# A drain instruction raises TensorE's two semaphores in the attention-terms stage of a GNN kernel

### Which function is being tuned?

```python
h = (x @ W).reshape(n, HEADS, -1)
al_src = (h * a_src).sum(-1)
al_dst = (h * a_dst).sum(-1)
e = jax.nn.leaky_relu(al_src[src] + al_dst[dst], 0.2)
m = jax.ops.segment_max(e, dst, num_segments=n)
ex = jnp.exp(e - m[dst])
den = jax.ops.segment_sum(ex, dst, num_segments=n)
alpha = ex / jnp.maximum(den[dst], 1e-16)
out = jax.ops.segment_sum(alpha[:, :, None] * h[src], dst, num_segments=n)
```

### What was edited?

The last lookup matmul and the spread matmul carry no semaphore increment any more. After each a drain instruction of TensorE follows, and the drain increments the same semaphore (`looked`, `spread`) by one. The waits of the other engines are the same, and so are all matmuls and their order.

```diff
                 for k in range(QU):
                     for n in range(3):
-                        last = nc.tensor.matmul(ps[q % 2][:, k, 0:2 * NT], low_hot[:, q % 2, k * P:(k + 1) * P],
-                                                parts[:, n].rearrange("p k j -> p (k j)"), start=(n == 0), stop=(n == 2))
-                last.then_inc(looked[q], 1)
+                        nc.tensor.matmul(ps[q % 2][:, k, 0:2 * NT], low_hot[:, q % 2, k * P:(k + 1) * P],
+                                         parts[:, n].rearrange("p k j -> p (k j)"), start=(n == 0), stop=(n == 2))
+                pe.drain().then_inc(looked[q], 1)
 
             def spread_keys(it, first):
                 for q in range(AQ):
                     pe.wait_ge(keys_in[q], 16 * (it + 1))
                     if q >= 2 or not first:
                         pe.wait_ge(*bank_before(low_ready, it, q))
-                    nc.tensor.matmul(ps_low[q % 2][:], m.spread_one[:], keys[:, q], start=True, stop=True).then_inc(spread[q], 1)
+                    nc.tensor.matmul(ps_low[q % 2][:], m.spread_one[:], keys[:, q], start=True, stop=True)
+                    pe.drain().then_inc(spread[q], 1)
                     if q >= 1:
                         look_up(it, q - 1, first)
                     elif not first:
```

### What does the profiler show before the change?

One profiled execution on the slowest core, in us unless ns is written; L12 is line 12 of the kernel. 1 busy time (PEld: TensorE's weight loads), 2 busy tenths in 40 slices (PEclk: granted clock), 3 DMA queues, 4 the chain that ended last, 5 costly groups with the idle time before them and its releaser, 6 DMA issues. The chain is left out here.

```text
span 11291.9 us, 135050 instructions
## 1 busy us (share of the span) xinstructions
PE 5780.6 (51%) x30105; PEld 4841.3 (43%) x30105; DVE 4723.1 (42%) x16306; ACT 1133.8 (10%) x2570; POOL 6814.7 (60%) x7484
## 2 busy tenths in 40 slices
PE   5555333334555544291777764344355556963333
PEld 4555323334554422161777733333244445833332
DVE  6666333333444401185666623333311213833334
ACT  0000000000000001180000000000122223820000
POOL 5666666665666654507666646666566665836665
PEclk6666555556666666555999975555666667975555
DMA  2111121112333311001666621111356655531111
GB/s 77 45 45 45 24 58 46 46 46 76 90 90 90 88 36 48 1 7 49 186 186 186 185 90 46 46 45 46 70 154 158 159 153 143 159 112 46 46 46 47
DMA packets 666146, 935.82 MB, mean 83 GB/s; under 512 B 276164, under 2 KB 445164, under 8 KB 665500
## 3 DMA queue, kind: packets, MB, share of 16 engines
q0 software_dynamic: 271328, 605.65, 20.2%
q1 hardware_dynamic: 295136, 324.43, 9.4%
q10 hardware_dynamic: 99548, 4.42, 0.7%
HBM read 790.93 MB, written 143.03 MB: 83 GB/s over the span
## 5 line engine op out<-in xcount | busy, mean ns | idle before, releaser
L556 PE MATMUL sage_windows<-sage_hot,sage_message 128*128 128x128 f32 x4992 | 1082.9, 394 | 1345.2 <-DVE sage_hot L388 595.5
L556 PE MATMUL block_windows<-block_hot,block_message 128*128 128x128 f32 x3328 | 943.1, 417 | 1292.2 <-DVE third_acc L476 429.6
L556 PEld LDWEIGHTS sage_windows<-sage_hot,sage_message 128*128 128x128 f32 x4992 | 972.9, 293 | 1455.5 <-issue 805.3
L556 PEld LDWEIGHTS block_windows<-block_hot,block_message 128*128 128x128 f32 x3328 | 762.0, 300 | 1419.7 <-issue 805.4
L1988 POOL DMA_INDIRECT eh_message<-t_q,all_position x880 | 833.2, 947 | 521.4 <-issue 243.4
L374 POOL DMA_INDIRECT block_message<-t_rel,all_src x832 | 790.2, 950 | 573.5 <-issue 210.4
L476 DVE TENSOR_TENSOR first_acc<-first_acc,sage_windows 128x128 f32 (+1 forms) x1664 | 590.9, 355 | 1179.0 <-remote 634.5
L374 POOL DMA_INDIRECT rgcn_message<-t_rel,all_src x832 | 789.6, 949 | 475.8 <-issue 204.0
L374 POOL DMA_INDIRECT gat_message<-t_h,all_src x832 | 790.3, 950 | 461.4 <-remote 202.8
L556 PE MATMUL gat_windows<-gat_hot,gat_message 128*128 128x128 f32 x6656 | 900.8, 292 | 327.9 <-issue 216.5
L374 POOL DMA_INDIRECT sage_message<-t_s,all_src x832 | 789.8, 949 | 460.4 <-issue 196.0
(11 more groups left out here) (429 smaller groups left out, 10362.0 us busy)
## 6 DMA issues: line engine op xcount, KB each, us to landing
eh_window<-t_p SPq DMA_DIRECT2D x880, 64.0 KB
t_hidden<-eh_hidden SPq DMA_DIRECT2D x110, 512.0 KB
sc_rows<-t_hidden SPq DMA_DIRECT2D x110, 512.0 KB, 3.5
eh_low_rows<-t_low SPq DMA_DIRECT2D x110, 256.0 KB
t_rel<-n_h SPq DMA_DIRECT2D x49, 512.0 KB, 2.6
eh_message<-t_q,all_position POOLq DMA_INDIRECT x880
block_message<-in_x,all_src POOLq DMA_INDIRECT x832
sage_message<-t_x,all_src POOLq DMA_INDIRECT x832
```

The lines of the kernel that those rows point to most:

```text
L556: last = nc.tensor.matmul(ps[k][:, b, :], message[u][:, f:f + P], hot[:, u, j * P:(j + 1) * P], start=(j == 0), stop=(j == heads - 1))
```

### What were the times without the change?

| what | before |
|---|---|
| time, median of 3 runs | 9337.53 us (9335.77 to 9339.21) |
| span of the profiled execution | 11291.9 us |
| PE busy, whole span | 5780.6 us (51%) |
| DVE busy, whole span | 4723.1 us (42%) |
| ACT busy, whole span | 1133.8 us (10%) |
| POOL busy, whole span | 6814.7 us (60%) |
| spread matmuls (128x512, bf16) | 208, 125.1 us busy |
| lookup matmuls (128x98, bf16) | 2496, 241.2 us busy |
| first and last lookup matmul start | 4357.3 and 5066.2 us |

### What was expected?

The quads on TensorE, 1.62 us each, were taken to end the block; 195 of them at 0.34 to 0.44 us more add 66 to 86 us to 9338 us: 9412 us predicted, range 9362 to 9440 us.

### What happened to the run time?

Run time went up by 1.1%.

The kernel with the drains takes 9436.61 us, median of four runs (9433.82 to 9440.55), against 9338.37 us for the kernel before in the same comparison: 98 us more, a ratio of 1.0106 with a 95% interval of 1.0094 to 1.0118. One thing has to be known for reading on: the profiled execution of the kernel before had a span of 11291.9 us, 21% over its unprofiled time, while that of the kernel after has 9438.7 us, which is its unprofiled time. Start times and waits of whole stages can therefore not be set side by side between these two; durations of single instructions can.

A forecast was written before the change was run, and what follows sets the result against it.

The forecast's parts named there:

- That the drain holds the engine: On TensorE, each drain holds the engine until the matmuls ahead have written; chance of a slower kernel 0.84.
- The price of a hand-over: Two per quad on TensorE, each a drain and uncovered weight load, 0.1 to 0.15 us together; quad 1.96 to 2.06 us.
- Which quads pay: Some 195 of 208 quads pay 0.34 to 0.44 us each; the 13 under GpSimd's transfers hide theirs.
- What ends the block: With GpSimd idle, the quads alone set the block's end, and the softmax stage waits for them.
- The sum: 195 quads times 0.34 to 0.44 us: the stage ends 66 to 86 us later.
- The prediction's rival: Drain holds back only the semaphore, not TensorE's next matmul: quad near 1.62 us, time 9338 us; within 0.2%: 0.13.
- The case between: Without profiling, quads advance beside GpSimd, so part of the drains' cost is hidden: about 9370 us; no own chance given.

### Why was the prediction right in direction and range, and short by a quarter?

The cause. The stage works in 208 quads of four edge tiles; in each, TensorE does one spread matmul (it copies the keys to all partitions) and one lookup of twelve matmuls, and the change puts a drain behind each of the two. The drains cost 98 us (9338.37 to 9436.61 us) because each of them keeps TensorE from being fed until the matmul ahead is through. Without drains the next matmul was under way while the last one was still finishing; with them TensorE stands still for 0.23 us twice in a quad, and a quad takes 2.18 instead of 1.62 us. Drains that raise nothing, with the semaphores raised by the matmuls as before, still cost 93 us (9428.27 against 9335.45 us). So it is the hold, and not the way the semaphore is raised, that costs; the signal's share is about 5 us by the traces. That the drain waits for the matmul, and does not just take time of its own, is read from the trace and from no run with another instruction in its place: the drain behind the spread lasts 583 ns against the spread's 581, and the pause that follows is the same 0.23 us behind one long matmul and behind twelve short ones.

- **That the drain holds the engine, and that this makes the kernel slower.** Right. The prediction put 0.84 on slower by more than 0.2%; it is 1.06%. The Trainium skill, page "TensorE: Matmul & The Clock Gate", section "Step-by-step: what each phase is for", says that the sequencer does not wait for a matmul's results to leave the array, and that the end of one matmul overlaps the beginning of the next. The traces agree: the lookup began 0.53 us after a spread of 0.60 us in the kernel before, and 0.23 us after the spread's end with the drain.

- **The price of a hand-over.** The step that failed in size. The prediction charged each of the two hand-overs of a quad (lookup to spread, spread to lookup) with a drain and a weight load that nothing covers, and estimated these at 0.10 to 0.15 us together, from no row that it named, with 1.96 to 2.06 us a quad as the result. The weight loads alone take 0.10 us (spread) and 0.14 us (lookup) in the trace, so next to nothing was left for the drain. The hand-over measured 0.23 us, of which 0.20 us pass before the weight load begins, and the quad 2.18 us. To it comes what the prediction did not have: at the turns of the loop, once in eight quads, the pause after the lookup's drain is 0.70 us, 0.47 more, together 12 us. With the drain after the spread alone the kernel lost 29 us, with the drain after the lookup alone 42 us, and the difference of 13 us is these turns.

- **Which quads pay.** Wrong. The prediction let 195 of 208 quads pay, those after GpSimd's transfers, and took the others for slowed by these transfers. That came from a profiled execution 21% longer than the kernel's real time, in which ScalarE's first pass began 33 us after the spread that it waits for; what caused that wait is not shown. In an execution of normal length, without drains and with fewer records for GpSimd, the quads run at 1.62 us beside GpSimd's transfers, and with the drains all 208 pay: the stage grew from 339.6 to 464.9 us, by 125 us.

- **What ends the block.** Wrong as well, the other way. The prediction let the quads end the block in the kernel before, so that every added us would count. With 40 of GpSimd's 240 record groups left out of this stage, and no drain, the kernel took 9307.70 us, 28 us less than before: GpSimd had ended the block, and the first 28 us that the drains add were hidden by it. 125.3 - 27.8 = 97.5 us, against 98 us measured.

- **The sum.** 66 to 86 us were forecast from 195 quads at 0.34 to 0.44 us with nothing hidden. It is 125 us, from 208 quads at about 0.55 us and some 11 us of loop turns, of which 28 us are hidden. The errors partly cancel, and that 9436.61 us still lies inside 9362 to 9440 us is partly luck: with all 125 us counted and nothing hidden the same sum gives about 9463 us, above the range.

- **The other ways it might have gone.** The prediction's rival was that a drain delays only the semaphore, so that ScalarE, occupied for 92% of a quad, keeps the pace and the time stays at 9338 us. It did not come: ScalarE fell to 67% and waits 0.64 us a quad for TensorE. The case between, in which quads advance beside GpSimd and part of the cost is hidden, is the one that holds, but at 9437 and not at about 9370 us, since each quad grew by more, and less was hidden, than was thought.

### What carries over to other kernels?

Let the last matmul of a group raise the semaphore itself, as the kernel before does; a drain behind it cost 0.28 us each here (quads of 1.90 and 1.91 us with one drain, 1.62 without), and behind the lookup it also laid bare 0.47 us at each turn of the loop. Before adding up a stage's cost, ask which engine ends the block and by how much: 28 us of slack on the quads' side made a loss of 125 us one of 98 us, and hid half of the 57 us that a drain behind the spread matmul alone adds. And where the profiled span is far from the timed one, read durations from it, but not which engine waits for which.

### What did the runs show of the hardware that was not expected?

A drain's row in the trace is no measure of its cost: it covers the work ahead of it in the queue. Behind the spread it reads 583 ns (median) with both drains, and 1510 ns where the lookup ahead has no drain of its own, though TensorE's pause is 0.23 us in both. The row from the kernel with the drain after the spread alone:

```profile
L1275 PEldq DRAIN  x208: 578/1510/1552, 3622.3 to 4015.2; - x104
```

The turn of TensorE's loop costs nothing that can be seen while matmuls are still in its queue (801 matmuls in 100 us, 1.62 us a quad across turns), and 0.47 us more than the usual pause when a drain stands between the lookup and the turn (0.70 against 0.23 us). That it is the branch that takes this time is a reading from its place in the loop.
